# SAGE layer of a graph network: the left weight applied in the gather pass, per tile of edges, in place of the node pass

**Trace summary.** The page is one execution under the profiler, slowest core; times in us unless marked ns, Lnnn a source line. Parts: engine busy times, 40 slices in busy tenths (PEclk is TensorE's granted clock), DMA queues, the critical chain, the costliest instruction groups (busy, mean ns, idle before and its releaser), DMA issues. The chain is left out here.

```text
span 3621.7 us, 69005 instructions
## 1 busy us (share of the span) xinstructions
PE 2804.0 (77%) x17690; PEld 2229.9 (62%) x17690; DVE 2313.4 (64%) x8426; ACT 1934.9 (53%) x4321; POOL 2357.6 (65%) x3396
## 2 busy tenths in 40 slices
PE   6887999999967779998344443366556779989999
PEld 4664665666637768888232332255446769967799
DVE  7776777777754449997111112889995665556655
ACT  9994666666645548887222222128883326632233
POOL 6774888989977753442777774134447765577655
PEclk9998999999979989999555555569998999989999
DMA  2222444444438777775111110008887879999999
GB/s 70 63 55 81 155 151 152 155 151 153 152 106 262 247 231 242 239 239 163 26 26 27 27 27 20 0 1 304 317 297 236 253 234 317 320 330 347 326 320 321
DMA packets 414681, 646.77 MB, mean 179 GB/s; under 512 B 77941, under 2 KB 132034, under 8 KB 414290
## 3 DMA queue, kind: packets, MB, share of 16 engines
q1 hardware_dynamic: 376658, 577.66, 47.4%
q0 software_dynamic: 37632, 64.70, 7.1%
HBM read 358.62 MB, written 257.80 MB: 170 GB/s over the span
## 5 line engine op out<-in xcount | busy, mean ns | idle before, releaser
L854 POOL DMA_INDIRECT e_rows<-h,src_row x392 | 399.8, 1020 | 119.3 <-issue 115.3
L1677 POOL COPY s_win<-sums 128x128 f32 x784 | 197.3, 295 | 172.8 <-PE s_pW L1781 151.1
L1315 DVE BATCH_NORM_STATS2 gat_bn<-gat_rows_in 128x6 f32<-128x128 f32 x196 | 42.8, 281 | 414.2 <-DMA gat_rows_in<-x,src_row 414.2
L932 ACT ACTIVATE e_side_T<-e_pT 128x512 f32<-128x512 f32 x196 | 107.1, 595 | 361.1 <-PE e_pT L981 361.0
L887 DVE TENSOR_TENSOR sums<-sums,e_pS 128x128 f32 x588 | 169.7, 289 | 196.8 <-PE e_pS L973 116.0
L1108 POOL COPY gin_win<-sums 128x128 f32 x392 | 140.2, 399 | 224.9 <-PE gin_pW L1230 212.1
L1383 PE MATMUL gat_pT<-ident,gat_h 128*128 128x128 f32 x196 | 54.6, 434 | 298.2 <-ACT gat_h L1350 298.2
L973 PE MATMUL e_pS<-e_hot,e_rows 128*128 128x128 f32 x1176 | 172.4, 292 | 130.0 <-DMA e_rows<-h,src_row 99.8
L1301 POOL DMA_INDIRECT gat_rows_in<-x,src_row x196 | 195.3, 996 | 85.7 <-issue 59.4
L172 POOL DMA_INDIRECT e_rows<-in_x,src_row x196 | 199.5, 1018 | 72.0 <-issue 58.8
L973 PEld LDWEIGHTS e_pS<-e_hot,e_rows 128*128 128x128 f32 x1176 | 148.9, 198 | 152.0 <-DMA e_rows<-h,src_row 116.1
(11 more groups left out here) (325 smaller groups left out, 9255.0 us busy)
## 6 DMA issues: line engine op xcount, KB each, us to landing
e_side_rows<-h SPq DMA_DIRECT2D x196, 256.0 KB, 4.4
gru_x<-in_x SPq DMA_DIRECT2D x98, 256.0 KB, 2.8
gru_win<-sums SPq DMA_DIRECT2D x392, 64.0 KB, 1.9
x<-gru_x SPq DMA_DIRECT2D x98, 256.0 KB, 2.2
h<-gru_h SPq DMA_DIRECT2D x98, 256.0 KB, 2.0
q<-e_side_out SPq DMA_DIRECT2D x98, 256.0 KB
gin_x<-x SPq DMA_DIRECT2D x98, 256.0 KB, 3.6
gin_q<-q SPq DMA_DIRECT2D x98, 256.0 KB, 4.8
```

The costliest lines, as they stand in the source:

```text
L854: pool.indirect_dma_start(g[:, k * GROUP + j, :], None, table, bass.IndirectOffsetOnAxis(K["src_row"][:, i:i + 1], 0), bounds_check=NODES_ ...
L932: act.activation(sT[:, q % 2, :], pT[q % 2][:], ACT.Identity).then_inc(sT_s, 1)
L1677: ins = pool.tensor_copy(tile(win[:, q % 2, :], j), Z[:, bass.ds(at[j], P)])
```

**Starting point.**

| what | value |
|---|---|
| median of 3 runs | 3625.29 us |
| the profiled execution's own time, and its span | 3623.55 us, 3621.7 us |
| TensorE matmul busy in the span | 2804.0 us (77%) |
| VectorE, ScalarE, GpSimd busy | 2313.4, 1934.9, 2357.6 us |
| gather pass e3: first to last gather issue | 2722.5 to 2976.9 us |
| node pass s1: first to last W_l product | 2988.0 to 3163.0 us |
| gather pass e4: first to last gather issue | 3171.6 to 3426.1 us |
| node pass s2: first to last W_l product | 3440.7 to 3616.4 us |

**Task.**

```python
def _sage_conv(x, edge_index, W_l, b_l, W_r):
    src, dst = (edge_index[0], edge_index[1])
    msgs = x[src]
    agg = jax.ops.segment_sum(msgs, dst, num_segments=x.shape[0])
    deg = jax.ops.segment_sum(jnp.ones((msgs.shape[0],), x.dtype), dst, num_segments=x.shape[0])
    agg = agg / jnp.maximum(deg, 1.0)[:, None]
    return agg @ W_l.T + b_l + x @ W_r.T

h = jnp.maximum(_layernorm(x, axis=-1), 0.0)
g = jax.nn.relu(_sage_conv(h, edge_index, W1_l, b1, W1_r))
x = x + _sage_conv(g, edge_index, W2_l, b2, W2_r)
```

**Patch.** W_l leaves the node pass: `turn_window` there turns the window with the identity. In the gather pass ScalarE copies each step's 128 x 512 sums to SBUF, TensorE multiplies them by W_l in one matmul of 512 columns a step later, and VectorE adds that product into `sums`, one step later than it did.

```diff
+        if inner is not None:
+            sS = c.sb(n("sums_out"), [P, 2, W]); pV = [c.ps(n(f"pV{b}"), [P, W]) for b in range(2)]
+            I0 = K["inner_passes"] * STEPS
+            K["inner_passes"] += 1
+        late = 1 if inner is None else 2
...
             def add_sums(s):
-                v.wait_ge(S["summed"], at0 + s + 1)
+                if inner is None:
+                    v.wait_ge(S["summed"], at0 + s + 1)
+                else:
+                    v.wait_ge(S["inner_product"], I0 + s + 1)
...
-                    v.tensor_tensor(z, z, tile(pS[s % 2], j), ALU.add).then_inc(S["added"], 1)
+                    v.tensor_tensor(z, z, tile((pS if inner is None else pV)[s % 2], j), ALU.add).then_inc(S["added"], 1)
...
-            for s in range(STEPS + 1):
+            for s in range(STEPS + late):
                 if s < STEPS:
                     hots(s)
-                if s >= 1:
-                    if how != "totals":
-                        side_add(2 * s - 2)
-                        side_add(2 * s - 1)
-                    add_sums(s - 1)
+                if how != "totals" and 1 <= s <= STEPS:
+                    side_add(2 * s - 2)
+                    side_add(2 * s - 1)
+                if s >= late:
+                    add_sums(s - late)
...
+            def copy_sums(s):
+                act.wait_ge(S["summed"], at0 + s + 1)
+                if s >= 2:
+                    act.wait_ge(S["inner_product"], I0 + s - 1)
+                act.activation(sS[:, s % 2, :], pS[s % 2][:], ACT.Identity).then_inc(S["inner_copied"], 1)
...
                     copy_T(2 * s)
                     copy_T(2 * s + 1)
+                    if inner is not None:
+                        copy_sums(s)
...
-                if s >= 2:
+                if s >= 2 and inner is not None:
+                    pe.wait_ge(S["inner_copied"], I0 + s - 1)
+                elif s >= 2:
                     pe.wait_ge(S["added"], (at0 + s - 1) * GROUP)
...
+            def inner_product(s):
+                pe.wait_ge(S["inner_copied"], I0 + s + 1)
+                if s >= 2:
+                    pe.wait_ge(S["added"], (at0 + s - 1) * GROUP)
+                pe.matmul(pV[s % 2][:], inner[:], sS[:, s % 2, :], start=True, stop=True).then_inc(S["inner_product"], 1)
...
                     product(2 * s)
                     product(2 * s + 1)
+                if inner is not None and s >= 1:
+                    inner_product(s - 1)
...
-        edge_sums(nc, A, K, "e3", K["h3"], (K["h3"], K["w1r"], K["p3"], "bias"), scaled=True)
-        spread_nodes(nc, A, K, "s1", K["p3"], K["g1"], w=K["w1l"], relu=True)
-        edge_sums(nc, A, K, "e4", K["g1"], (K["g1"], K["w2r"], K["y3"], "table"), scaled=True)
-        spread_nodes(nc, A, K, "s2", K["y3"], out, w=K["w2l"])
+        edge_sums(nc, A, K, "e3", K["h3"], (K["h3"], K["w1r"], K["p3"], "bias"), scaled=True, inner=K["w1l"])
+        spread_nodes(nc, A, K, "s1", K["p3"], K["g1"], relu=True)
+        edge_sums(nc, A, K, "e4", K["g1"], (K["g1"], K["w2r"], K["y3"], "table"), scaled=True, inner=K["w2l"])
+        spread_nodes(nc, A, K, "s2", K["y3"], out)
```

More of the change, by code:

```diff
@@ L785, in _, with edge_sums @@
                     back(q - 3)
-def edge_sums(nc, A, K, tag, table, side, scaled=False):
+def edge_sums(nc, A, K, tag, table, side, scaled=False, inner=None):
     S = K["sem"]
@@ L1805 @@
 gru_mv0 gru_rs0 gru_r gru_gate_h gru_t gru_gate_i gru_u gru_hT gru_gate_z gru_aT gru_gate_r
-summed added hot cleared nought_set e1_edge_sum e1_vector gat_vector gat_loaded gat_ready gat_products
+summed added hot cleared inner_copied inner_product nought_set e1_edge_sum e1_vector gat_vector gat_loaded gat_ready gat_products
 node_xo node_h node_hot node_win node_win_turned node_spread node_bn node_mv node_sd node_rs node_nm node_zr node_sum
@@ L1824, in program @@
             S[name] = [newsem(f"{name}{k}") for k in range(count)]
-        K = {"sem": S, "edge_passes": 1, "node_passes": 2, "side_passes": 0, "gathers": {k: 64 * len(range(k, STEPS, DEEP)) for k in range(DEEP)}}
+        K = {"sem": S, "edge_passes": 1, "node_passes": 2, "side_passes": 0, "inner_passes": 0, "gathers": {k: 64 * len(range(k, STEPS, DEEP)) for k in range(DEEP)}}
         for name, shape, dt in (("sums", [P, SUMS], F32), ("ident", [P, P], F32), ("eps", [P, 1], F32),
```

**Predicted.** Transfers were to take over from TensorE in the node passes, and TensorE from GpSimd's gathers in the second gather pass: -20 + 14 + 4 = -2 us, with a little more hope on the node side, giving 3621 us (3604 to 3638).

**Outcome.** The edit hardly moved the run time (+0.37%).

The changed kernel is slower. Its median is 3640.01 us over 9 runs (3636.33 to 3650.82) beside 3629.06 us over 9 runs of the kernel before; the ratio is 1.0037 (95% interval 1.0021 to 1.0053): 11 us between the medians, 13 us by the ratio. The profiled execution's span is 3647.9 us. The node pass ahead of e3, which nobody touched, took about 280 or about 291 us from one execution to the next (278.5 in the profiled one of before, 289.9 in that of after); why, was not found.

A forecast was written before the change was run, and what follows sets the result against it.

The forecast's parts named there:

- 4 us of later ends: Gather passes: each ends later by one more round of additions, about 2 us, so 4 us in the sum.
- E4 bound by TensorE: Second gather pass: TensorE's step reaches 5.5 us, over the gathers' 5.22, so the pass grows by 14 us.
- E3 unharmed but for its end: First gather pass: without the bias matmul the step stays under 5.22 us; only the end comes about 2 us later.
- Node passes 10 us shorter each: Both node passes: 0.1 us off each of 98 groups as transfers take over from TensorE, 20 us in all.
- the floor that was worked out from throughput: Node passes: by 330 and 365 GB/s, a group can't go much below 1.61 to 1.70 us.
- the rival: Node passes, from the follow-ups: late places hold them; four buffers of places would give 156 to 162 us; no chance given.
- The way to end slower: Node passes gain almost nothing with three stores in flight, second gather pass pays fully: about 3640 us; slower by over 0.2%: 0.25.

**Why the prediction was wrong.**

The time forecast was 3621 us (3604 to 3638), from 20 us off the two node passes, 14 us more in the second gather pass and 4 us of later ends; measured was 3640.01 us beside 3629.06, slower by 0.37% (0.21 to 0.53%). By the traces the two gather passes together grew by 18.3 us, where 18 were forecast; the node passes fell by 6.4 us, where 20 were. Another 4 us of the distance is the kernel before, which had 3625.29 us in the three runs that the forecast started from. The cause is that the second gather pass e4 grew by 16.1 us (267.8 to 283.9) because TensorE became its limit, while the two node passes, from which the gain was to come, hardly moved: three stores in flight held them, and with six (and 20 buffers of rows) they fell to 159.6 and 156.7 us.

- **E4 bound by TensorE: right.** The step was said to go from 4.63 to 5.5 us, over the 5.22 us of four gathers, for 14 us and about 2 of a later end. It measured 5.44 us, TensorE was busy for 50.0 of 50 us, and the pass grew by 16.1 us, 14.1 of them over the steps and 1.8 behind them. That 14 came out is in part luck: 5.44 us is worth 48 x 0.22 = 10.6 us, and the other 3.5 come from a long first step (8.4 us before, 8.6 after), which TensorE before made up in the next ones at 4.57 us each and now could not. With the bias matmul left out of e4, a step of 4.42 us, and with everything else of the change in place, e4 was back at 268.4 us. With the change made in the first convolution alone it was at 267.4 us.
- **E3 unharmed but for its end: right.** Its step has no bias matmul, and TensorE stayed at 43.5 busy us in 50; 2 us were forecast, 2.2 measured.
- **Node passes 10 us shorter each, because transfers take over from TensorE at 1.61 to 1.70 us a group: wrong, and the step that failed.** It took the transfers' share of 0.95 at 330 GB/s as nearly full, and 365 GB/s as the most there is. The passes changed by -5.5 and -0.9 us, the first within the scatter of that pass. What held them was a count of slots: a 256 KB store took about 5.4 us to land and three may be in flight, so one leaves per 1.8 us or so (1.75 measured), and TensorE's 1.78 us before had merely stood at the same height. With six stores in flight and 20 buffers of rows the transfers ran at 389 GB/s and a group took 50 us x 12 records / 397 = 1.51 us, below the floor that was worked out from throughput; the two passes fell to 159.6 and 156.7 us. With half the bytes per store and three slots the rate fell to 271 GB/s, so the bytes alone had not set the pace. VectorE's waits for the places, the rival, were not the cause: with four buffers of places in place of two and nothing else, nothing moved (185.0 and 182.7 us).
- **The way to end slower was named.** It said that with three stores in flight the node passes gain almost nothing and e4 pays in full, about 3640 us. It got too little weight: the 5.3 us that stores took to land before, divided by three, is 1.77 us, the very pace of the pass, and that quotient was to be had from the trace before and was not formed. The store queue of the kernel before had also waited 45.8 us of 155 for earlier stores.

Had the slots been there, the change would have paid: with six stores in flight, 20 buffers of rows and four of places beside it the kernel took 3599.22 us, 0.9903 (0.9871 to 0.9935) of before. That the kernel before would gain nothing from the slots alone is argued from TensorE's 50 busy us in 50 there and was not run, so how the gain divides between the change and the slots is not shown.

The Trainium skill, HBM Reference, section Specifications (TRN2), gives about 358 GB/s as a core's share of memory bandwidth and says that a core streaming alone measures well above it, about 425 GB/s. The trace of the run with six stores agrees with the second half as far as it goes: 389 GB/s on this one core over 50 us of a node pass, above 358; 425 was not reached. Perfetto Trace Analysis of the Trainium skill, section Transposes, advises a transpose where a turn is wanted and not a standard matmul. No run here does the same turn both ways. What the trace shows is that a window turned with the identity is one record of TensorE and its product with W_l was two, and that having one in place of two shortened s2 by 0.9 us while another limit stood at the same height.

**What to carry to other kernels.**

Before an engine that is busy all the time is relieved, work out the pace of every other limit of that stage, and of the slots too: median time to landing, divided by the number of transfers that may be in flight, is the least time per transfer as long as the landing time stays. It is a suspicion and no proof, since landing times move with the load (4.3 us for half the bytes, 6.3 with six in flight); raise the number in flight and see whether the pace moves. Here the next such quotient, four loads of 6.0 us, already stood at 1.50 us, the pace that the pass then had. Work moved into another stage must fit under that stage's pace: the same matmul, 0.86 us a step, cost 2 us in the gather pass whose step had room under 5.22 us, and 16 us in the one whose step stood at 4.63. A share of 0.95 of the DMA engines is no proof of full transfers; allow more of them in flight, or make them smaller, and see whether the rate holds.

**What the runs showed of the hardware.**

- The transfers of these passes (reads and writes of DRAM in 2 KB pieces, 256 KB each) went from 331 GB/s at a share of 0.98 to 389 GB/s at 1.04 in 50 us of the last pass when six stores in place of three were allowed in flight, with 20 buffers of rows in place of 12, and a store's landing rose only from 5.5 to 6.3 us.
- One float32 matmul of 512 columns held TensorE for 0.86 us, as two records; four of 128 columns each took 8 x 111 ns = 0.89 us, with weight loads running beside them (both at a granted clock of 1.00). One wider matmul with the weight kept saved almost nothing there.
- The bias matmul, 3 rows deep in bfloat16, cost more than its own record of 0.39 us: a dense product took 1.40 us with it, where its 8 float32 records alone take 0.89 us, and without it the step was 5.44 - 4.42 = 1.02 us shorter for two of them.
